# Edge tiles of 128 with a sum each, score weights as one set, the own product in four pieces, and ScalarE scaling seven of eight tiles

### Which function is being tuned?

```python
N, E, D = 6250, 106250, 512      # nodes, edges, width
h = relu(layernorm(x))
# layer 0: relational convolution, 4 edge types
h_all = einsum('nd,rdf->nrf', h, rel_W) + rel_b
agg = segment_sum(h_all[src, edge_type], dst) / max(degree, 1)
x1 = ln1(h + h @ self_W + self_b + agg)
x = x + ln2(x1 + gelu(x1 @ W1 + b1) @ W2 + b2)
# layer 1: two graph attentions of 4 heads x 64, src->dst and dst->src
h = relu(layernorm(x))
def gat(src, dst):
    g = h @ W
    e = leaky_relu(a_s[src] + a_d[dst], 0.2)
    ex = exp(e - segment_max(e, dst)[dst])
    return segment_sum(ex / segment_sum(ex, dst)[dst] * g[src], dst) + bias
x = x + relu(batchnorm(concat(gat(src, dst), gat(dst, src)) @ W_fuse + b_fuse))
```

### What was edited?

Padding is to 128 edges, so that a tile belongs to one block: 878 tiles, padded up to 880, hence 439 pairs in the relational stage and 220 batches in the attention stage. Every tile has a sum and an add of its own; the relational sums rotate over three PSUM slots, the attention sums over four banks in two rounds a batch. The block numbers of a pair or batch are loaded with one call. The product of the nodes with their own weights, four matmuls in one place every eighth group, is spread over every other pair. The destination scores take the three bfloat16 parts as one set of 24 weight columns, a copy by ScalarE, and one product with a 0/1 matrix that adds the parts; the score bank is single. VectorE scales one tile of a batch, ScalarE seven. Smaller edits (padding keys, semaphores of the first stage, buffers of the node network shared) are left out below.

```diff
-SG = 2
-SE = SG * P
-
-NG = (E + NB * (SE - 1)) // SE
-NTILE = NG * SG
+SE = P
+
+NTILE = (E + NB * (SE - 1)) // SE
...
+def load_blocks(nc, engine, ap, max_val):
+    return nc.values_load_multi_w_load_instructions(ap, engines=[engine], min_val=0, max_val=max_val)[1]
...
                     dve.wait_ge(s_place, d + 1)
                     link(V.tensor_tensor(before[d], in_order[:, d], before[d], ALU.not_equal))
-                if d in (0, 1) and k % 2 == 1:
+                if d in (0, 1) and k % 2 == 0:
                     V.tensor_scalar(before[d], before[d], NEVER, None, ALU.mult).then_inc(s_fresh, 1)
 
             def step(k, u, r):
                 if isinstance(k, int):
                     strips(k)
-                if live(k, NG):
+                if live(k, NPR):
                     if reused(k, RP):
-                        dve.wait_ge(s_sum, k - 1)
-                    for j in range(SG):
-                        V.tensor_scalar(hot[:, u % RP, j], iota_row[:], local[:, bass.ds(k * SG + j, 1)], None,
+                        dve.wait_ge(s_sum, (k - 1) * PR)
+                    for j in range(PR):
+                        V.tensor_scalar(hot[:, u % RP, j], iota_row[:], local[:, bass.ds(k * PR + j, 1)], None,
                                         ALU.is_equal).then_inc(s_hot, 1)
-                if live(k - 1, NG):
-                    b = dve.value_load(group_block[0:1, 0, bass.ds(k - 1, 1)], min_val=0, max_val=NB - 1)
+                if live(k - 1, NPR):
+                    q = k - 1
+                    at = q * PR % BT
+                    blocks = load_blocks(nc, mybir.EngineType.DVE, tile_block[0:1, q * PR // BT, 0, at:at + PR], NB - 1)
                     if k == 1:
                         V.tensor_copy(half(0), p_zero[:, 0].unsqueeze(1).broadcast_to([P, HALF // 512, 512])).then_inc(s_add, 1)
                         dve.wait_ge(s_set, CLEAR)
-                    dve.wait_ge(s_sum, k)
-                    dve.wait_ge(s_add, k)
-                    at = acc[:, bass.ds(b * W1, W1)]
-                    V.tensor_tensor(at, at, p_sum[:, (u + 1) % RP, D - HD:D - HD + W1], ALU.add).then_inc(s_add, 1)
-
-            all_steps(NG, RING, 1, step)
+                    for j, b in enumerate(blocks):
+                        dve.wait_ge(s_sum, q * PR + j + 1)
+                        dve.wait_ge(s_add, 1 + q * PR + j)
+                        at = acc[:, bass.ds(b * W1, W1)]
+                        V.tensor_tensor(at, at, p_sum[:, (q * PR + j) % SLOTS_B, D - HD:D - HD + W1], ALU.add).then_inc(s_add, 1)
+
+            all_steps(NPR, RING, 1, step)
...
-                pe.wait_ge(s_hot, k * SG + SG)
-                if reused(k, RP):
-                    pe.wait_ge(s_add, k)
-                pe.wait_ge(s_rows[u], r * (16 * SG) + 16 * SG)
-                for j in range(SG):
-                    T.matmul(p_sum[:, v, D - HD:D], hot[:, v, j], rows[u][j][:, 0:HD], start=(j == 0), stop=(j == SG - 1))
-                    m = T.matmul(p_sum[:, v, D:D - HD + W1], hot[:, v, j], rows[u][j][:, HD:W1], start=(j == 0), stop=(j == SG - 1))
-                m.then_inc(s_sum, 1)
-                n = (k - OWN_AT) // OWN_EVERY
-                if 0 <= n < NB and (k - OWN_AT) % OWN_EVERY == 0:
-                    pe.wait_ge(s_own, KD)
-                    pe.wait_ge(s_turned[n % 2], n // 2 * 16 + 16)
-                    pe.wait_ge(s_set, CLEAR)
-                    if n >= 2:
-                        pe.wait_ge(s_self_out, n - 1)
-                    for c in range(KD):
-                        m = T.matmul(p_zero[:, n % 2], hT[:, n % 2, c * P:(c + 1) * P], own_w[:, c], start=(c == 0), stop=(c == KD - 1))
-                    m.then_inc(s_self, 1)
-
-            all_steps(NG, RING, 0, step)
+                pe.wait_ge(s_hot, k * PR + PR)
+                pe.wait_ge(s_rows[u], r * (16 * PR) + 16 * PR)
+                for j in range(PR):
+                    t = k * PR + j
+                    if t >= SLOTS_B:
+                        pe.wait_ge(s_add, 1 + (t - SLOTS_B) + 1)
+                    T.matmul(p_sum[:, t % SLOTS_B, D - HD:D], hot[:, v, j], rows[u][j][:, 0:HD], start=True, stop=True)
+                    T.matmul(p_sum[:, t % SLOTS_B, D:D - HD + W1], hot[:, v, j], rows[u][j][:, HD:W1], start=True, stop=True).then_inc(s_sum, 1)
+                n, c = (k - OWN_AT) // OWN_EVERY, (k - OWN_AT) % OWN_EVERY
+                if 0 <= n < NB and c % 2 == 0:
+                    c //= 2
+                    if c == 0:
+                        pe.wait_ge(s_own, KD)
+                        pe.wait_ge(s_turned[n % 2], n // 2 * 16 + 16)
+                        pe.wait_ge(s_set, CLEAR)
+                        if n >= 2:
+                            pe.wait_ge(s_self_out, n - 1)
+                    m = T.matmul(p_zero[:, n % 2], hT[:, n % 2, c * P:(c + 1) * P], own_w[:, c], start=(c == 0), stop=(c == KD - 1))
+                    if c == KD - 1:
+                        m.then_inc(s_self, 1)
+
+            all_steps(NPR, RING, 0, step)
 
...
     UNROLL = RING * R2
     TB = 2 * BT
-    GB = TB // SG
+    BANKS = 4
     H2 = 2 * H
-    GE = SG * P
-    ORDER = [0, 2, 1, 3]
-    ADDS = [H, H, 1, 1]
+    ORDER = [0, 4, 1, 5, 2, 6, 3, 7]
+    ADDS = [H, H, 1, 1, 1, 1, 1, 1]
     EACH = sum(ADDS)
+    OWN = 1
+    SCALED = [4, 1, 5, 2, 6, 3, 7]
+    TURN_AT, KEEP_AT = 3, 5
+    PH = PARTS * H2
     PIECES = 3
     with ExitStack() as ctx:
         aD = g["aD"]
         rest = sb(ctx, "restE", [P, 2, NB, H])
         first_int = sb(ctx, "first_intE", [2 * H, NBATCH], I32)
-        s_part, s_first, s_zero = sems(ctx, "e_part e_first e_zero")
-        NPART = 1 + 2 * (2 * PARTS - 1)
+        s_part, s_first, s_zero, s_expand, s_turned = sems(ctx, "e_part e_first e_zero e_expand e_turned")
+        NPART = 2 + 1 + 2 * (2 * PARTS - 1)
         stage = sb(ctx, "stageE", [P, RING, TB], I32)
         rows = [sb(ctx, f"rowsE{i}", [P, TB, ROW]) for i in range(RING)]
...
-        p_e = ps(ctx, "p_eE", [P, R2, 512])
+        sel = sb(ctx, "selE", [PH, H2], BF16)
+        turned = sb(ctx, "turnedE", [PH, BE], BF16)
+        p_e = ps(ctx, "p_eE", [P, 512])
+        p_part = ps(ctx, "p_partE", [P, 512])
         p_ahead = ps(ctx, "p_aheadE", [P, 512])
         p_mix = ps(ctx, "p_mixE", [P, 512])
         p_w, p_c = p_mix[:, 0:BT * H2], p_mix[:, 64:64 + H2]
         p_weight, p_local = p_mix[:, 128:128 + BT * H2], p_mix[:, 192:192 + TB]
-        p_s = ps(ctx, "p_sE", [P, GB, 512])
+        p_s = ps(ctx, "p_sE", [P, BANKS, 512])
         (s_stage, s_hotT, s_hot, s_e, s_scaled, s_leaky, s_ahead, s_top, s_diff, s_drop, s_kept, s_carried, s_change, s_c,
          s_factor, s_w, s_weight, s_local, s_msg, s_msg_act, s_sum, s_add, s_set) = sems(
...
-                for n, i in enumerate(ORDER):
+                for n in range(0, TB, 2):
                     if reused(k, RING):
-                        pool.wait_ge(s_sum, (k - RING) * GB + (n + 1))
+                        pool.wait_ge(s_sum, (k - RING) * TB + (n + 2))
                         pool.nop(nofuse=True)
-                    for t in range(i * SG, i * SG + SG):
+                    for t in ORDER[n:n + 2]:
                         nc.gpsimd.indirect_dma_start(
                             out=rows[u5][:, t], out_offset=None, in_=g["gat_rows"],
...
-                    for j in range(BT):
-                        for h in range(H):
-                            at = rows[w][:, BT + j, h * HW:(h + 1) * HW]
-                            S.activation(at, at, ACT.Copy, scale=weight[:, v, j, H + h:H + h + 1]).then_inc(s_msg_act, 1)
-                if live(k - AHEAD, NBATCH):
-                    q, v = k - AHEAD, (u - AHEAD) % R2
-                    act.wait_ge(s_drop, q + 1)
-                    if reused(q, R2):
-                        act.wait_ge(s_change, q - 1)
-                    S.activation(kept[:, v:v + 1], drop[:, v:v + 1], ACT.Exp).then_inc(s_kept, 1)
+                for n in range(len(SCALED) + 1):
+                    if n == TURN_AT and live(k - AHEAD + 1, NBATCH):
+                        q = k - AHEAD + 1
+                        act.wait_ge(s_expand, q + 1)
+                        if reused(q, 1):
+                            act.wait_ge(s_e, q)
+                        S.copy(turned[:], p_part[0:PH, 0:BE]).then_inc(s_turned, 1)
+                    if n == KEEP_AT and live(k - AHEAD, NBATCH):
+                        q, v = k - AHEAD, (u - AHEAD) % R2
+                        act.wait_ge(s_drop, q + 1)
+                        if reused(q, R2):
+                            act.wait_ge(s_change, q - 1)
+                        S.activation(kept[:, v:v + 1], drop[:, v:v + 1], ACT.Exp).then_inc(s_kept, 1)
+                    if n < len(SCALED) and live(k - AHEAD - 1, NBATCH):
+                        t, v, w = SCALED[n], (u - AHEAD - 1) % R2, (u - AHEAD - 1) % RING
+                        for c in range(t // BT * H, t // BT * H + H):
```

(126 more changed lines are left out.)

88 lines of the change are left out of this document (44 added, 44 removed).

### What does the profiler show before the change?

How to read it: one execution, slowest core, us unless ns; L and a number is a source line. 1 busy time by engine, 2 the same in 40 slices (tenths; PEclk the granted TensorE clock), 3 DMA queues, 4 the chain that set the end, 5 groups by cost and what they waited for, 6 DMA issues and landing times. The chain is left out here.

```text
span 5586.6 us, 91661 instructions
## 1 busy us (share of the span) xinstructions
PE 4841.2 (87%) x23609; PEld 3402.7 (61%) x23609; DVE 3987.6 (71%) x9003; ACT 1994.6 (36%) x7016; POOL 2672.7 (48%) x2794
## 2 busy tenths in 40 slices
PE   9999967888888879999996888888788788888797
PEld 4444445666666657777775666666566566666554
DVE  4888875444444446555558988999899998999943
ACT  8211110000000024444443544555445554545534
POOL 0000037777777710000006777777777777777600
PEclk9999989999999999999997998998999999999999
DMA  3322257777777751111115555555555555555713
GB/s 141 121 102 103 100 177 224 228 225 230 228 228 226 216 104 60 55 61 53 61 44 128 137 137 137 137 139 138 137 137 139 137 136 138 138 138 138 124 46 147
DMA packets 328656, 767.47 MB, mean 137 GB/s; under 512 B 64588, under 2 KB 138076, under 8 KB 321820
## 3 DMA queue, kind: packets, MB, share of 16 engines
q0 software_dynamic: 163168, 497.60, 33.7%
q1 hardware_dynamic: 130348, 174.25, 11.0%
q10 hardware_dynamic: 34704, 90.53, 4.2%
HBM read 643.30 MB, written 118.83 MB: 136 GB/s over the span
## 5 line engine op out<-in xcount | busy, mean ns | idle before, releaser
L1157 POOL DMA_INDIRECT rowsE<-gat_rows,stageE x1856 | 1782.5, 960 | 1511.1 <-ACT stageE L1195 945.3
L698 POOL DMA_INDIRECT rowsB<-rel_rows,stageB x926 | 888.3, 959 | 1109.8 <-ACT stageB L681 780.8
L1375 PE MATMUL p_sE<-rowsE,hotE 128*128 128x260 f32 x3712 | 994.3, 427 | 0.0
L1223 ACT ACTIVATE rowsE<-rowsE,weightE 128x65 f32<-128x65 f32 x3712 | 915.1, 335 | 5.8 <-issue 0.9
L1375 PEld LDWEIGHTS p_sE<-rowsE,hotE 128*128 128x128 f32 x3712 | 769.9, 213 | 135.0
L826 PE MATMUL p_sumB<-rowsB,hotB 128*128 128x256 f32 x1852 | 576.5, 393 | 212.5 <-DMA rowsB<-rel_rows,stageB 154.8
L1395 PE MATMUL p_eE<-ident,rowsE 128*8 128x128 f32 x3712 | 492.2, 291 | 263.4 <-DMA rowsE<-gat_rows,stageE 263.3
L809 DVE TENSOR_TENSOR acc<-acc,p_sumB 128x513 f32 x463 | 319.3, 690 | 518.2 <-PE p_sumB L827 512.2
L561 PE MATMUL p_oA<-acc,hTA 128*128 128x512 f32 x1568 | 685.4, 593 | 0.1
L1395 PEld LDWEIGHTS p_eE<-ident,rowsE 128*8 128x8 f32 x3712 | 341.5, 95 | 392.7 <-DMA rowsE<-gat_rows,stageE 303.1
L826 PEld LDWEIGHTS p_sumB<-rowsB,hotB 128*128 128x128 f32 x1852 | 331.7, 191 | 370.2 <-issue 212.0
(11 more groups left out here) (201 smaller groups left out, 6228.9 us busy)
## 6 DMA issues: line engine op xcount, KB each, us to landing
placeE<-local_rows SPq DMA_DIRECT2D x464, 128.0 KB
rel_rows<-acc ACTq DMA_DIRECT2D x49, 1024.0 KB, 3.9
rowsE<-gat_rows,stageE POOLq DMA_INDIRECT x1856
rowsB<-rel_rows,stageB POOLq DMA_INDIRECT x926, 3.8
gat_rows<-tableC ACTq DMA_DIRECT2D x98, 134.0 KB, 2.0
xinA<-in_x SPq DMA_DIRECT2D x49, 256.0 KB, 2.6
turned_rows<-hTA SPq DMA_DIRECT2D x49, 256.0 KB, 4.0
in_order<-turned_rows SPq DMA_DIRECT2D x49, 256.0 KB, 4.6
```

Of the source, the lines that this page charges most:

```text
L698: nc.gpsimd.indirect_dma_start(out=rows[u][j][:, 0:D], out_offset=None, in_=g["rel_rows"], in_offset=bass.IndirectOffsetOnAxis(ap=stage[:, ...
L1157: nc.gpsimd.indirect_dma_start(out=rows[u5][:, t], out_offset=None, in_=g["gat_rows"], in_offset=bass.IndirectOffsetOnAxis(ap=stage[:, u5, ...
L1223: S.activation(at, at, ACT.Copy, scale=weight[:, v, j, H + h:H + h + 1]).then_inc(s_msg_act, 1)
L1375: m = T.matmul(p_s[:, i, 0:TW], hot[:, v, i * SG + j], rows[w][:, i * SG + j, 0:TW], start=(j == 0), stop=(j == SG - 1))
```

### How long did it take before?

| | before |
|---|---|
| median of 3 runs | 5587.86 us |
| the profiled execution's own time | 5588.39 us |
| its span | 5586.6 us |
| TensorE busy, matmul | 4841.2 us (87%) |
| VectorE busy | 3987.6 us (71%) |
| GpSimd busy | 2672.7 us (48%) |
| ScalarE busy | 1994.6 us (36%) |
| gathers of the relational stage | 926, 888.3 us busy, about 764 to 2000 us of the span |
| gathers of the attention stage | 1856, 1782.5 us busy, about 2946 to 5294 us of the span |

### Faster or slower?

Run time went up by 4.8%.

The changed kernel takes 5851.2 us (median of 4 runs, 5849.25 to 5855.34) against 5586.07 us: a ratio of 1.0475, 95% interval 1.0458 to 1.0492, 265 us slower where 163 us faster was forecast.

A forecast was written before the change was run, and what follows sets the result against it. GpSimd's issue of row gathers was taken to bound both edge stages. 88 us less in the attention stage and about 75 in the relational one, other stages unchanged, made 163 us less: 5425 us, range 5360 to 5530.

The forecast's parts named there:

- 10.25 was forecast: Attention stage: expected us a batch; 220 batches make 2255 us against 2343 before, 88 us less.
- The gathers set the pace of both edge stages: Both edge stages run at GpSimd's gather issue: 10.1 us an attention batch, 2.60 us a relational pair.
- VectorE at 9.8 us a batch: Attention stage: 9.1 us less 0.8 for scaling plus 1.5 for whole adds; fits under the gathers, but hardly.
- The slower side: Attention: single score bank and second sums close one chain, 11.3 us a batch, 5656 us in all; chance of slower 0.08.
- ScalarE fits: Attention stage: 5.0 us a batch gains 12 scalings of 0.25 us and one copy, about 8.6 us, under the gathers.
- The single score bank: Attention stage: one more place where VectorE may wait for TensorE, part of the slower case's 11.3 us chain.
- The relational stage was to give 75 us: Relational stage: 24 pairs of 2.60 us are 62 us, plus part of 65.4 us of TensorE waiting spared.
- The pieces of the own product: Relational stage: the own product in four pieces should spare part of 65.4 us of waiting for TensorE.

### Why was the prediction wrong?

**Main cause.** Of 265 us, the attention stage lost 294 and the stages ahead of it gave 31 back. A batch there went from 10.10 to 11.95 us, where 10.25 was forecast, because two strings of nearly 12 us came into being side by side, and each holds the pace when the other is cut. One is VectorE's own: 9.7 us of work and 2.2 us in which it loads eight block numbers into registers with nothing running meanwhile. The other is a closed chain: VectorE's maxima of the scores, its first add, TensorE's second round of sums (which needs the bank that this add frees), the next scores, ScalarE's slope, maxima again, 11.55 us on the mean. In the changed kernel VectorE's own string is the longer: in 125 of 126 batches the maxima began more than 0.1 us after the slope that they need, 0.41 us on the mean, where in two other runs, in which VectorE did wait for the slope, they began 0.02 to 0.04 us after it. With the loads alone moved under VectorE's scans the kernel took 5918 us, with the scores alone put ahead of the second round 6156 us (there VectorE also waited 1.03 us a batch for the later sums), with both 5655 us, where the changed kernel took 5851.

**The gathers set the pace of both edge stages: right before, and after it in the relational stage alone.** The gathers stood back to back at 1.26 us. In the attention stage of the changed kernel GpSimd waits 310.5 of 1500 us for sums; in the relational stage a pair still takes 2.61 us.

**VectorE at 9.8 us a batch: the work was right, the loads were left out.** It is busy 1215.67 us in 125.5 batches, 9.7 us. This is the step that failed first: the sum was made from busy time alone, and put the register loads, which the profile does not count as busy, at nothing. Before, four were issued behind two operations of 1.20 and 1.22 us, and the operations that follow them, the scaling and L1345, show no idle time at all (the last figure of a line):

```profile
L1330 DVE TENSOR_TENSOR hotE<-iota_row,p_mixE 128x1024 f32<-128x1024 f32 x148 | 177.3, 1198 | 0.0
...
L1345 DVE TENSOR_SCALAR factorE<-p_mixE 128x8 f32<-128x8 f32 x149 | 22.3, 150 | 0.0
```

The change put eight into one call behind an operation of 0.47 us, and VectorE stood 2.18 us a batch ahead of the maxima. 9.7 + 2.2 is the whole 11.9 us. Two runs show that this idle time is no wait for another engine: with the scores put ahead of the second round the slope was done at least 3.99 us before the maxima in every batch and VectorE stood 2.21 us all the same, and with VectorE scaling four tiles again the idle time kept its 2.17 us and the batch grew by the 0.8 us of work. The Trainium skill ("Runtime: NRT & Kernel Launch", section "Instruction fetch mechanics") gives about 200 ns a register for the register loads that the runtime injects. By that figure an estimate for eight is 1.6 us; 2.1 to 2.2 us were measured here for the kernel's own loads with the sixteen range checks that stand behind them, and no run tells loads and checks apart.

**The slower side was named, and given 8%.** The prediction saw the chain (scores, slope, maxima, first adds, last sums) and put it at an estimated 11.3 us and 5656 us. That is the second step that failed: the chain took 11.55 us in the changed kernel, and by that sum it would have held a batch well over the forecast 10.25 us even without the loads. That the size came so near is in part luck. The estimate's chain holds all four first adds, 2.35 us in the batch shown, but the second round waits for the first of them only and began 0.91 us after the maxima. What it lacked was the clock: the chain makes TensorE wait 2.1 us for VectorE's first add, and after that pause the granted clock was 0.52, nearly all at the lower of the two levels, through a second round that took 3.68 us, where the first round of the same size took 2.02 at 1.00. In the run with loads and scores both moved, without that pause ahead of the second round, the granted clock was 0.96 on the mean, against 0.86 in the changed kernel. Lengthening the chain by 1.2 us of work that VectorE does anyway cost 1.7 us a batch, with the granted clock at 0.75. With the loads moved under the scans the chain itself was the pace, at 12.24 us, because 0.53 us were put into its maxima.

**ScalarE fits: right.** Its seven tiles are what the trace names most often ahead of the sums (347.0 us of waiting in 1500). The counts speak against the name. Here are the lines of the changed kernel from 2900 to 4202.4 us, just before a second round begins:

```profile
L1248 ACT ACTIVATE rowsE<-rowsE,weightE 128x65 f32<-128x65 f32 x2930 | 734.2, 334 | 2.3
...
L1383 PE MATMUL p_sE<-rowsE,hotE 128*128 128x260 f32 x1656 | 540.9, 476 | 242.3 <-ACT rowsE L1248 133.1 <-DVE acc L1294 104.4
```

2930 scalings, 28 a batch, are 104.6 batches, and 1656 matmul records, 16 a batch, are 103.5: ScalarE is a batch ahead of the sums, and what the second round waits for is the bank that VectorE's add frees. With four tiles scaled by each engine the kernel took 6024 us.

**The single score bank: not waited for in the changed kernel.** There, in a batch read from the timeline, VectorE's last use of it ended at 4225.40 us and the next scores began at 4229.92. It was single in the run with loads and scores both moved as well, where VectorE had no wait before the maxima left. Only with the scores put ahead and the loads left in place did TensorE wait for it, 1.77 us a batch; what part of that run's 6156 us is the bank's stays open.

**The relational stage was to give 75 us and gave 34.** From its first gather to the first of the attention stage it took 2148.3 us instead of 2181.8. The 62 us for 24 pairs less are there at 2.6 us a pair, but from 800 to 1000 us of the span 121 gathers were issued instead of 142: there VectorE still prepares the sorted strips, was busy 144.08 us instead of 113.25, and the second add of each pair came on top. 21 gathers of 1.3 us are 27 us. That the second add is the cause was not tried alone. The pieces of the own product spared no waiting: GpSimd waited 0.21 us a pair for TensorE, 0.19 before.

**What is left.** With loads and scores both moved the kernel is still 1.1% slower than before: VectorE is busy 1362.08 us in 136 batches, 10.0 us, stands 0.44 us behind the scans for what is left of the loads and 0.44 us for sums. That makes nearly all of its 11.03 us, with 9.2 us of work before; twelve batches of 10.1 us less do not pay for it.

### What carries over to other kernels?

Before an engine with 0.3 us to spare gets more work, list everything in its queue, and not only what the profile counts as busy: register loads and checks show as idle time, and may be hidden behind an operation that runs meanwhile: here two behind one of 1.20 us cost nothing, and four behind one of 1.28 us still left 0.26. When adds free the banks that the next sums need, follow the loop through all engines back to its start, and price its matmuls at the clock that they will get after the pause that the loop itself makes. Compare the end of what an engine is said to wait for with its own start: a gap of many times the shortest one seen says that it waited for something else. Where two limits nearly tie, one experiment at a time condemns both the right and the wrong theory; run the square.

### What did the runs show of the hardware?

One call that loads eight block numbers into registers, with two range checks each, held VectorE for 2.1 to 2.2 us behind a 0.47 us operation, most plainly in the run in which the slope that it might have waited for was at least 3.99 us old in every batch. Two calls of four behind scans of 1.28 and 1.20 us left 0.26 and 0.18 to 0.19 us on the mean. The trace gave the loads' idle time to the last semaphore (ScalarE's slope, 269.3 of 273.8 us) as long as that semaphore came up to about 1 us before, and called it "issue" only where the slope was done longer (0.93 to 1.76 us in the run with four tiles scaled by each engine). A true wait for the slope ended 0.02 to 0.04 us after it, in all 232 batches of the runs with the adds and with the loads moved. After a pause of TensorE of 2.1 us the granted clock of the next eight matmuls was 0.52 and they took 3.68 us, where eight of the same size took 2.02 us at 1.00.
